# Output weights loaded raw into the cached keys' place at the end of attention, and no wait for stores between the stages

## The chip, the cores and the metric

The kernel runs on one core of one Trainium2 chip. Times are device microseconds (us) of one execution. Three runs of the kernel before gave 2304.72, 2308.65 and 2310.87 us, median 2308.65; the profile comes from a further execution.

## The reference, cut to what matters

64 sequences of 32 tokens, 512 wide. A page-cached attention (32 query heads, 8 key heads, head size 128, 16 pages of 32 cached keys each) is added to x, then three low-rank adapters, two of them with a full 512x512 weight. The adapters are chosen per sequence.

```
q, k, v = x Wq^T, x Wk^T, x Wv^T ; q, k = rope(rmsnorm(.))
k_all = [k_cache[block_table], k] ; v_all = [v_cache[block_table], v]
o = softmax(mask(q k_all^T / sqrt(D))) v_all
x = x + o Wo^T
x = x + x W1^T + b1 + (x A1^T) B1^T
x = x + (x B2^T) A2^T
x = x + x W3^T + b3 + 2 (x A3) B3
```

All matrices are float32. Each large product is made of three matmuls on high and low parts: ScalarE (ACT) casts the operand to its high part, VectorE (DVE) subtracts to get the low part, and TensorE (PE) computes high x high, low x high and high x low.

## The kernel before, in words

Three stages follow one another, each a block of five engine programs with a barrier of all engines at its end.

**project** makes q, k and v of all tokens and stores them to scratch in DRAM. **attend** works through 64 sequences of 8 key heads (a "unit" is one head of one sequence). SyncE (SP) issues the key loads of sequence b+1 while b is worked on: `load_keys` waits until the low parts of sequence b-1 are made, then issues 18 transfers. The first 8 sequences read keys from DRAM, while `sequence` copies the whole cache, 8 MB, into the on-chip tensor `kcache` in 8 parts of 1 MB (L730); the later sequences read their pages from `kcache` (L695). GpSimd (POOL) gathers the value rows, 4 gathers of 512 KB per sequence, one sequence ahead (L762), on a DMA queue of its own (q0; SP's is q1). DVE turns the finished output of a sequence in two halves (`turn_out`, L910) into the buffer `oT` (called e_vout in the profile), each after the store of the same half of the sequence before has landed, and SP stores each half to scratch (`store`, L710). The stores of the last two sequences come last in SP's program, and behind them SP waits until all have landed.

**finish** has 16 tiles of 128 tokens. For each it multiplies the attention output by the output weights in 8 chunks of 4 heads (12 matmuls of 512 columns per chunk, L1334), adds x, and runs the three adapter layers of the tile before between the chunks (`chain`, L1351 to L1376). In tile 0 the 32 pieces of the output weights (`woT`, 256 KB each) come through a ring of 5 stage buffers: SP loads one (L1149) when DVE has freed its place, ACT casts it into `woh` (L1234), DVE subtracts into `wol` (L1302), and PE waits for each piece. The attention outputs of a chunk (`o_raw`) are loaded two chunks ahead (L1142, L1153), cast (`split_high`, L1212) and subtracted (`split_low`, L1266). After chunk 1 of tile 0 DVE also does `set_up` (L1251 to L1259). The 8 pieces of the adapters' weights (`baseT`) go the same way in tile 1. The order of SP's program is written out by hand:

```
for p in loads_of(t, c):
    wait(sp, w_lo_ready, p - STAGES + 1)
    sp.dma_start(stage[:, p % STAGES, :], src)
```

Of the kernel before, what the change touches and what calls it, by code (L numbers as in the profile page):

```python
# [24 lines left out]
P = 128  # L25
# [30 lines left out]
X_PIECES = 8  # L56
X_STAGES = 4
# [33 lines left out]
class Early:  # L91


    def __init__(self, nc, ctx):
        def sb(name, shape, dt=F32):
            return ctx.enter_context(nc.sbuf_tensor("e_" + name, shape, dt))

        self.first_keys = sb("first_keys", [P, (NPP + 1 + REP) * HK * PSIZE])
        self.first_blocks = self.first_keys[:, :].rearrange("d (j h s) -> d j h s", h=HK, s=PSIZE)
        self.seqlen_i = sb("seqlen_i", [P, BATCH], I32)  # L100
        self.seqlen = sb("seqlen", [P, BATCH])
        self.vrow = sb("vrow", [P, BATCH * CACHED // P], I32)
# [10 lines left out]
        self.rows_ready = ctx.enter_context(nc.semaphore("e_rows_ready"))  # L113

# [459 lines left out]
def attend(nc, ps, a, scratch, early):  # L574


    with ExitStack() as ctx:
# [29 lines left out]
        kcache = sb("kcache", [P, PAGES, HK, PSIZE])  # L607
# [26 lines left out]
        o_stored = [sem("o_stored0"), sem("o_stored1")]  # L634
# [41 lines left out]
        def _(sp):  # L676
# [54 lines left out]

            sp.dma_start(block_table[:, :], a["block_table"]).then_inc(block_table_loaded, 16)
# [285 lines left out]
def finish(nc, ps, a, scratch, out):  # L1018


    with ExitStack() as ctx:
# [6 lines left out]
        QUARTER = HQ // 8  # L1028
        CHUNKS = HQ // QUARTER
# [7 lines left out]
        bwl = sb("bwl", [P, 2, KT, HID], F32R)  # L1037
        o_raw = sb("o_raw", [P, 2, BPT, QUARTER, SEQ])
# [60 lines left out]

        def pieces_of(t, c):  # L1100
            if is_number(t, 0):
                return range(QUARTER * c, QUARTER * (c + 1))
            return {0: range(HQ, HQ + KT), 2: range(HQ + KT, PIECES)}.get(c, ()) if is_number(t, 1) else ()

        def loads_of(t, c):
            if is_number(t, 0):
                return range(QUARTER * c, QUARTER * (c + 1) if c + 1 < CHUNKS else HQ + KT)
# [24 lines left out]
        def o_chunk(t, c):  # L1132
            return scratch["o"][bass.ds(BPT * t, BPT), :, QUARTER * c:QUARTER * c + QUARTER, :]\
                .rearrange("b d h s -> d b (h s)")

# [4 lines left out]
        def _(sp):  # L1140
            for c in range(2):
                sp.dma_start(as_loaded(o_raw, c), o_chunk(0, c)).then_inc(o_loaded[c], 16)  # L1142

            def tile(t, par):
                for c in range(CHUNKS):
                    for p in loads_of(t, c):
                        wait(sp, w_lo_ready, p - STAGES + 1)
                        src = a["woT"][:, p, :] if p < HQ else a["baseT"][:, (p - HQ) // KT, p % KT, :]
                        sp.dma_start(stage[:, p % STAGES, :], src).then_inc(stage_loaded[p % STAGES], 16)  # L1149
                    if not (is_number(t, TILES - 1) and c + 2 >= CHUNKS):  # L1150
                        sp.wait_ge(o_lo_ready, CHUNKS * t + c + 1)
                        ahead = (t, c + 2) if c + 2 < CHUNKS else (t + 1, c + 2 - CHUNKS)
                        sp.dma_start(as_loaded(o_raw, c % 2), o_chunk(*ahead)).then_inc(o_loaded[c % 2], 16)  # L1153
# [53 lines left out]
        def _(act):  # L1207
            def split_high(t, c):
                n, par = CHUNKS * t + c, c % 2
                act.wait_ge(o_loaded[par], 16 * (CHUNKS // 2 * t + c // 2 + 1))  # L1210
                wait(act, o_used, n - 1)
                act.copy(oh[:, par, :, :].rearrange("d h (b s) -> d h b s", b=BPT),  # L1212
                         o_raw[:, par, :, :, :].rearrange("d b h s -> d h b s")).then_inc(o_hi_ready, 1)
# [34 lines left out]
        def _(dve):  # L1248
# [14 lines left out]
            def split_low(t, c):  # L1263
# [3 lines left out]
                                  o_raw[:, par, :, :, :].rearrange("d b h s -> d h b s"),  # L1267
# [30 lines left out]
            def tile(t, par):  # L1298
                for c in range(CHUNKS):
                    for p in pieces_of(t, c):  # L1300
                        dve.wait_ge(w_hi_ready, p + 1)
                        dve.tensor_tensor(piece(p, False), stage[:, p % STAGES, :],  # L1302
# [92 lines left out]
def build(nc, a, out):  # L1395
# [6 lines left out]
    with nc.psum_tensor("banks", [P, 8, 512], F32) as ps:  # L1402
        with ExitStack() as ctx:
            early = Early(nc, ctx)
            project(nc, ps, a, scratch, early)
            attend(nc, ps, a, scratch, early)
        finish(nc, ps, a, scratch, out)
# [72 lines left out]
```

## Time and profile before

| | before |
|---|---|
| median of 3 runs (2304.72 to 2310.87) | 2308.65 us |
| profiled execution, its time | 2311.04 us |
| its span in the trace | 2309.2 us |
| mean granted TensorE clock | 0.991 |
| PE busy | 2255.6 us (98%) |
| DVE / ACT / POOL busy | 1628.2 / 1540.2 / 922.9 us |
| DMA, mean over the span | 214 GB/s |

Times in rows are microseconds from the start of the span. A line such as L1334 is a line of the kernel before; "SPq" rows are transfers issued by SP, whose duration is that of the issue alone; in brackets behind a row stand the idle time ahead of it and what ended it. Since PE is busy 98% of the span, the places to look at are the few in which it is not.

### The profile page before, as it was taken

To read this page: it belongs to the slowest core of one execution; us is meant where nothing else is said; L and a number is where in the kernel's file an instruction comes from. 1 tells how busy PE (TensorE), PEld (TensorE's weight loads), DVE (VectorE), ACT (ScalarE), POOL (GpSimd) and SP (SyncE) were. 2 spreads that over 40 slices of the span, in tenths; PEclk is the share of its full clock that TensorE was granted. 3 is DMA by queue.
4 is the path that set the end of the run, shared out by engine and by line. 5 is a ranking of instruction groups with operands and counts; after the bars stand their busy time and mean duration, and the time that the engine had idled before them with its cause. 6 is when DMAs were issued, how large, how long until landed. Compare 5 with 4: busy or idle time off the path is not lost. (4 is left out here: it accounts for less than half of the span.)

```text
span 2309.2 us, 51980 instructions
## 1 busy us (share of the span) xinstructions
PE 2255.6 (98%) x15334; PEld 2010.9 (87%) x15334; DVE 1628.2 (71%) x2913; ACT 1540.2 (67%) x4297; POOL 922.9 (40%) x947
## 2 busy tenths in 40 slices
PE   9999999998998999999999999999978999999998
PEld 7888888887998999999999999999966777777776
DVE  6799999964887888888888888888865222222222
ACT  4788888865886888888888888888854222222222
POOL 1233323312443444444444444444424444444443
PEclk9999999999999999999999999999989999999999
DMA  5344433446997999999989899999956333333331
GB/s 196 93 141 125 137 115 113 137 139 232 350 369 258 312 308 311 309 302 318 307 302 314 295 317 309 301 311 311 312 171 209 96 101 95 95 100 98 92 101 59
DMA packets 422575, 494.27 MB, mean 214 GB/s; under 512 B 39605, under 2 KB 343269, under 8 KB 420072
## 3 DMA queue, kind: packets, MB, share of 16 engines
q1 hardware_dynamic: 376744, 346.16, 46.6%
q0 software_dynamic: 45760, 147.31, 18.9%
q8 instruction: 26, 0.43, 0.1%
q14 instruction: 45, 0.37, 0.0%
HBM read 289.90 MB, written 88.08 MB: 164 GB/s over the span
## 5 line engine op out<-in xcount | busy, mean ns | idle before, releaser
L984 PE MATMUL banks<-a_v,a_probsT 128*128 128x128 f32 x4096 | 545.2, 276 | 9.5 <-ACT a_probsT L830 5.2
L984 PEld LDWEIGHTS banks<-a_v,a_probsT 128*128 128x128 f32 x4096 | 501.0, 193 | 11.0 <-ACT a_probsT L830 6.0
L864 DVE CUSTOM_DVE_ANT_0 a_probs<-banks,a_mask 128x544 f32<-128x544 f32 x512 | 371.0, 725 | 127.4 <-PE banks L953 124.1
L821 ACT ACTIVATE a_probs<-a_probs,a_nmax 128x544 f32<-128x544 f32 x512 | 385.5, 753 | 38.3 <-DVE a_nmax L864 38.2
L830 ACT COPY a_probsT<-banks 128x512 f32<-128x512 f32 x448 | 262.6, 586 | 131.9 <-PE banks L963 110.7
L951 PE MATMUL banks<-a_kqhi 128*128 128x272 f32 x1024 | 339.7, 332 | 6.6 <-DVE a_nmax L864 6.3
L762 POOL DMA_INDIRECT a_v<-in_v_rows,a_vrow_now x248 | 279.8, 1128 | 98.1 <-issue 98.1
L1195 POOL DMA_INDIRECT f_down<-in_down,f_down_now x192 | 216.6, 1128 | 244.4 <-PE banks L1376 194.6
L963 PE MATMUL banks<-e_ident,a_probs 128*128 128x128 f32 x2048 | 308.4, 273 | 0.0
L544 PE MATMUL banks<-p_wh,p_xh 128*128 128x512 f32 x768 | 299.1, 389 | 2.0 <-DVE p_wl L410 1.4
L544 PE MATMUL banks<-p_wl,p_xh 128*128 128x512 f32 x768 | 298.8, 389 | 0.0
L544 PE MATMUL banks<-p_wh,p_xl 128*128 128x512 f32 x768 | 298.8, 389 | 0.0
L953 PE MATMUL banks<-a_kqhi,a_kqlo 128*128 128x272 f32 x1024 | 297.7, 291 | 0.0
L952 PE MATMUL banks<-a_kqlo,a_kqhi 128*128 128x272 f32 x1024 | 295.9, 289 | 0.0
L317 POOL TENSOR_TENSOR p_rinv<-p_mean_sq,p_minus_half 128x8 f32<-128x8 f32 x80 | 134.6, 1683 | 340.0 <-DVE p_mean_sq L474 340.0
L1334 PE MATMUL banks<-f_woh,f_oh 128*128 128x512 f32 x512 | 227.3, 444 | 24.2 <-DVE f_wol L1302 21.6
L776 POOL COPY a_probs_new<-a_probs 128x128 f32<-128x128 f32 x128 | 37.1, 290 | 527.1 <-ACT a_probs L821 527.1
L963 PEld LDWEIGHTS banks<-e_ident,a_probs 128*128 128x128 f32 x2048 | 245.7, 141 | 0.0
L854 DVE TENSOR_TENSOR a_kqlo<-a_kqraw,a_kqhi 128x672 fp32r<-128x672 f32 x256 | 220.2, 860 | 10.3 <-ACT a_kqhi L813 10.2
L360 ACT ACTIVATE p_xstage<-banks 128x128 f32<-128x128 f32 x640 | 174.8, 321 | 76.9 <-PE banks L544 75.8
L1212 ACT CAST f_oh<-f_o_raw 128x512 fp32r<-128x512 f32 x128 | 79.7, 622 | 218.9 <-PE banks L1334 203.4
L854 DVE TENSOR_TENSOR a_kqlo<-e_first_keys,a_kqhi 128x672 fp32r<-128x672 f32 x256 | 218.1, 852 | 0.3 <-ACT a_kqhi L813 0.3
(131 smaller groups left out, 4513.0 us busy)
## 6 DMA issues: line engine op xcount, KB each, us to landing
a_kqraw<-a_kcache SPq DMA_DIRECT2D x448, 128.0 KB
e_first_keys<-a_kcache SPq DMA_DIRECT2D x432, 128.0 KB
q_scratch<-p_xstage SPq DMA_DIRECT2D x128, 256.0 KB, 2.8
o_scratch<-e_vout SPq DMA_DIRECT2D x128, 256.0 KB
f_o_raw<-o_scratch SPq DMA_DIRECT2D x128, 256.0 KB, 2.8
e_first_keys<-q_scratch SPq DMA_DIRECT2D x32, 512.0 KB
a_kqraw<-q_scratch SPq DMA_DIRECT2D x32, 512.0 KB
p_wraw<-in_w_all SPq DMA_DIRECT2D x11, 1024.0 KB, 5.3
```

Of the source, the lines that this page charges most:

```text
L544: last = pe.matmul(ps[:, n % BANKS, :], x_part[:, t // X_TILES, kt, cols], w_part[:, c, kt, :], start=(kt == 0 and x_part is xh and w_part ...
L762: pool.indirect_dma_start(v[:, par, j, :], None, a["v_rows"], bass.IndirectOffsetOnAxis(ap=rows[:, j:j + 1], axis=0)).then_inc(v_loaded[pa ...
L821: act.activation(probs[:, n % SLOTS, :], probs[:, n % SLOTS, :], ACT.Exp, bias=nmax[:, n % RING:n % RING + 1], scale=-1.0, accum_out=sums[ ...
L830: act.copy(probsT[:, par, :, :].rearrange("k j q -> k (j q)"), ps[:, turn_bank(n), :])\
L854: dve.tensor_tensor(kqlo[:, n % RING, :].rearrange("d (j s) -> d j s", s=PSIZE), kqraw[par][:, :, n % HK, :], kqhi[:, n % RING, :].bitcast ...
L864: dve.tensor_tensor_reduce(probs[:, n % SLOTS, :].rearrange("q (a k) -> q a k", a=2), ps[:, 0:2, 0:HALF_KEYS], mask[:, (n // HK) % 2, :].r ...
L951: pe.matmul(out, kqhi[:, slot, q_cols], kqhi[:, slot, keys], start=True, stop=False)
L952: pe.matmul(out, kqhi[:, slot, q_cols], kqlo[:, slot, keys], start=False, stop=False)
L953: last = pe.matmul(out, kqlo[:, slot, q_cols], kqhi[:, slot, keys], start=False, stop=True)
L963: last = pe.transpose(ps[:, turn_bank(n), P * j:P * j + P], probs[:, n % SLOTS, P * j:P * j + P], ident[:, :])
L984: last = pe.matmul(ps[:, OUT_BANK + n % HALF_HEADS, out_cols(half)], probsT[:, par, j, :], v[:, b_par, j, D * (n % HK):D * (n % HK) + D], ...
L1334: last = pe.matmul(ps[:, par, :], o_part[:, c % 2, h, :], w_part[:, QUARTER * c + h, :], start=(c == 0 and h == 0 and o_part is oh and w_p ...
```

## The change

The output weights are no longer loaded in `finish`. `kcache` and `wol` are placed at the right end of the on-chip memory, 64 KB per partition each, so that they cover the same bytes. When the keys of the last sequence have been copied out of `kcache`, SP loads the raw output weights there in 8 chunks of 1 MB: three after `sequence(62)`, five after `sequence(63)`. The attention outputs of chunks 0 and 1 of tile 0 are loaded into the key buffer of the even sequences once sequence 62 is done with it. In `finish`, ACT and DVE read these places directly, DVE subtracting in place, and the stage ring (now 4 buffers) serves `baseT` alone. SP no longer waits for the last stores at the end of `attend`, but in `finish`, ahead of the `baseT` loads of tile 0's last chunk. The diff, cut to its core:

```diff
-        kcache = sb("kcache", [P, PAGES, HK, PSIZE])
+        kcache = ctx.enter_context(nc.sbuf_tensor("a_kcache", [P, PAGES, HK, PSIZE], F32, side="right"))
...
+        handover.wo = kcache[:, :, :, :].rearrange("p g h s -> p (g h s)").rearrange("p (h n) -> p h n", h=HQ)
+        handover.first_o = early.first_keys[:, 0:2 * BPT * QUARTER * SEQ]\
+            .rearrange("d (u b h s) -> d u b h s", u=2, b=BPT, h=QUARTER)
...
+            def load_wo(first, end):
+                for c in range(first, end):
+                    heads = slice(QUARTER * c, QUARTER * c + QUARTER)
+                    sp.dma_start(handover.wo[:, heads, :], a["woT"][:, heads, :]).then_inc(handover.wo_loaded[c], 16)
+            def load_first_o():
+                sp.wait_ge(kq_lo_ready, HK * (BATCH - 1))
+                for stored in o_stored:
+                    sp.wait_ge(stored, 16 * BPT)
+                for c in range(2):
+                    sp.dma_start(handover.first_o[:, c, :, :, :].rearrange("d b h s -> d b (h s)"),
+                                 o_chunk(scratch, 0, c)).then_inc(handover.first_o_loaded[c], 16)
...
             sequence(BATCH - 2, 0, kcache)
+            sp.wait_ge(kq_loaded[1], 16 * (NPP + 2) * BATCH // 2)
+            load_wo(0, 3)
             sequence(BATCH - 1, 1, kcache)
+            load_first_o()
+            load_wo(3, O_CHUNKS)
             for b in (BATCH - 2, BATCH - 1):
                 for half in range(HALVES):
                     store(b, half)
-            for half in range(HALVES):
-                sp.wait_ge(o_stored[half], 16 * BATCH)
...
-        STAGES = 5
+        STAGES = 4
-        stage = sb("stage", [P, STAGES, HID])
-        woh = sb("woh", [P, HQ, HID], F32R)
-        wol = sb("wol", [P, HQ, HID], F32R)
+        wol = ctx.enter_context(nc.sbuf_tensor("f_wol", [P, HQ, HID], F32R, side="right"))
...
+        def raw(p):
+            return handover.wo[:, p, :] if p < HQ else stage[:, (p - HQ) % STAGES, :]
...
-            for c in range(2):
-                sp.dma_start(as_loaded(o_raw, c), o_chunk(0, c)).then_inc(o_loaded[c], 16)
...
+                    if is_number(t, 0) and c == CHUNKS - 1:
+                        for stored in handover.o_stored:
+                            sp.wait_ge(stored, 16 * BATCH)
                     for p in loads_of(t, c):
-                        wait(sp, w_lo_ready, p - STAGES + 1)
-                        src = a["woT"][:, p, :] if p < HQ else a["baseT"][:, (p - HQ) // KT, p % KT, :]
-                        sp.dma_start(stage[:, p % STAGES, :], src).then_inc(stage_loaded[p % STAGES], 16)
+                        if p - HQ >= STAGES:
+                            sp.wait_ge(w_lo_ready, p - STAGES + 1)
+                        sp.dma_start(stage[:, (p - HQ) % STAGES, :], a["baseT"][:, (p - HQ) // KT, p % KT, :])\
+                          .then_inc(stage_loaded[(p - HQ) % STAGES], 16)
                     if not (is_number(t, TILES - 1) and c + 2 >= CHUNKS):
-                        sp.wait_ge(o_lo_ready, CHUNKS * t + c + 1)
+                        if not (is_number(t, 0) and c < 2):
+                            sp.wait_ge(o_lo_ready, CHUNKS * t + c + 1)
...
                     for p in pieces_of(t, c):
-                        act.wait_ge(stage_loaded[p % STAGES], 16 * (p // STAGES + 1))
-                        act.copy(piece(p, True), stage[:, p % STAGES, :]).then_inc(w_hi_ready, 1)
+                        if p < HQ:
+                            act.wait_ge(handover.wo_loaded[p // QUARTER], 16)
+                        else:
+                            act.wait_ge(stage_loaded[(p - HQ) % STAGES], 16 * ((p - HQ) // STAGES + 1))
+                        act.copy(piece(p, True), raw(p)).then_inc(w_hi_ready, 1)
```

SP's program from the value loads of sequence 63 to the first loads of `finish`, before (a row in brackets waits for the semaphores named; x6 is six times the same row; L710 are the stores):

```order
L704 DMA a_v_new<-v_scratch 32x2x128 [waits a_seq_done]
L704 DMA a_v_new<-v_scratch 32x2x128 x3
L710 DMA o_scratch<-e_vout 128x512 [waits a_oT_ready] x6
L577 UNCONDITIONAL_BRANCH [waits a_o_stored1,a_o_stored0]
L1139 UNCONDITIONAL_BRANCH [waits barrier_Pool_Activation_PE_DVE_SP_release]
L1142 DMA f_o_raw<-o_scratch 128x4x128 x2
L1149 DMA f_stage<-in_woT 128x512 x4
L1153 DMA f_o_raw<-o_scratch 128x4x128 [waits f_o_lo_ready]
```

and in the changed kernel, from the same place (L761 loads output weights, L769 the first attention outputs, L735 are the stores; L1198 and L1192 load o_raw and baseT in `finish`):

```order
L729 DMA a_v_new<-v_scratch 32x2x128 [waits a_seq_done]
L729 DMA a_v_new<-v_scratch 32x2x128 x3
L761 DMA a_kcache<-in_woT 128x2048 [waits e_kq_loaded1]
L761 DMA a_kcache<-in_woT 128x2048 x2
L735 DMA o_scratch<-e_vout 128x512 [waits a_oT_ready] x2
L769 DMA e_first_keys<-o_scratch 128x4x128 [waits h_o_stored1,h_o_stored0,a_kq_lo_ready]
L769 DMA e_first_keys<-o_scratch 128x4x128
L761 DMA a_kcache<-in_woT 128x2048 x5
L735 DMA o_scratch<-e_vout 128x512 [waits a_oT_ready] x4
L599 UNCONDITIONAL_BRANCH
L1182 UNCONDITIONAL_BRANCH [waits barrier_Pool_Activation_PE_DVE_SP_release]
L1198 DMA f_o_raw<-o_scratch 128x4x128 x2
```

Between the value loads and the last four stores eight loads of 1 MB and two of 256 KB now stand in SP's program, and the wait for the last stores has gone from ahead of the barrier.

ACT's program at the start of `finish`, before:

```order
L1206 UNCONDITIONAL_BRANCH [waits barrier_Pool_Activation_PE_DVE_SP_release]
L1212 CAST f_oh<-f_o_raw 128x512 [waits f_o_loaded0]
L1234 CAST f_woh<-f_stage 128x512 [waits f_stage_loaded0]
L1234 CAST f_woh<-f_stage 128x512 [waits f_stage_loaded1]
L1234 CAST f_woh<-f_stage 128x512 [waits f_stage_loaded2]
L1234 CAST f_woh<-f_stage 128x512 [waits f_stage_loaded3]
L1212 CAST f_oh<-f_o_raw 128x512 [waits f_o_loaded1]
L1234 CAST f_woh<-f_stage 128x512 [waits f_stage_loaded4]
```

and in the changed kernel:

```order
L1251 UNCONDITIONAL_BRANCH [waits barrier_Pool_Activation_PE_DVE_SP_release]
L1260 CAST f_oh<-e_first_keys 128x512 [waits h_first_o_loaded0]
L1285 CAST f_woh<-a_kcache 128x512 [waits h_wo_loaded0] x4
L1260 CAST f_oh<-e_first_keys 128x512 [waits h_first_o_loaded1]
L1285 CAST f_woh<-a_kcache 128x512 [waits h_wo_loaded1] x4
L1260 CAST f_oh<-f_o_raw 128x512 [waits f_o_used,f_o_loaded0]
```

The casts of the weights now wait once for each chunk of four pieces, on transfers issued in the stage before.

## Rows read from the trace of the kernel before

**Rows 1.** Windows by stage: busy us of each engine (instructions), PE clock, DMA share, GB/s.

```profile
534.00:1705.00 1171.00, 1154.80 (x10401) 1135.90 (x10405) 1000.27 (x2109) 979.53 (x1984) 509.10 (x571) 0.99 0.91 306
1705.00:1757.00 52.00, 30.34 (x113) 20.56 (x106) 31.96 (x51) 25.31 (x42) 23.90 (x26) 0.80 0.81 254
```

**Rows 2.** Waits from 1705 to 1757: us in total, times, longest us.

```profile
PE banks L1334 <- DVE f_wol L1302: 21.6, 8, 13.9
...
ACT f_woh L1234 <- DMA f_stage<-in_woT: 16.2, 16, 3.4
```

**Rows 3.** Timeline, attention to finish: start, duration, line, operation, x, [idle before <- releaser].

```profile
1704.65 0.73 PE L997 MATMUL banks<-a_v_new,a_probsT_new 32*128 32x128 f32 x16
1719.28 0.77 PE L1334 MATMUL banks<-f_woh,f_oh 128*128 128x512 f32 x1 [13.90 <-DVE f_wol L1302]
...
1707.61 0.92 SPq L710 DMA_DIRECT2D o_scratch<-e_vout  x2
1710.79 0.95 SPq L1142 DMA_DIRECT2D f_o_raw<-o_scratch  x2
...
1706.87 1.30 DVE L910 STREAM_TRANSPOSE e_vout<-a_o_out 128x512 f32<-128x512 f32 x2
```

**Rows 4.** Timeline in tile 0: ACT casts, DVE subtractions and set_up.

```profile
1726.37 2.56 ACT L1234 CAST f_woh<-f_stage 128x512 fp32r<-128x512 f32 x4 [1.31 <-DMA f_stage<-in_woT]
...
1725.52 1.34 DVE L1251 MEMSET f_up<- 64x1536 f32 x1 [0.38 <-issue]
...
1727.68 0.30 DVE L1259 TENSOR_SCALAR f_down_row<-f_down_adapter,f_partition 128x192 int32<-128x192 int32 x1
...
1728.52 2.48 DVE L1302 TENSOR_TENSOR f_wol<-f_stage,f_woh 128x512 fp32r<-128x512 f32 x4
...
1753.12 2.89 DVE L1302 TENSOR_TENSOR f_wol<-f_stage,f_woh 128x512 fp32r<-128x512 f32 x4 [0.18 <-ACT f_woh L1234]
...
1757.14 0.69 DVE L1315 TENSOR_TENSOR f_x_now<-f_x_in,banks 128x512 f32<-128x512 f32 x1 [0.52 <-PE banks L1334]
```

**Rows 5.** Timeline in tile 1: PE's wait; the chain's last chunk.

```profile
1762.31 0.50 PE L1334 MATMUL banks<-f_woh,f_oh 128*128 128x512 f32 x1 [1.86 <-DVE f_ol L1266]
...
1792.63 5.49 PE banks L1334 x24
```

**Rows 6.** SP at the barrier from project to attend: last store, first transfer.

```profile
533.19 0.33 SPq L280 DMA_DIRECT2D v_scratch<-e_vout  x1
533.92 0.30 SPq L732 DMA_DIRECT2D a_block_table<-in_block_table  x1
```

**Rows 7.** SP's first store of sequence 61, the next after the value loads of 63.

```profile
1679.68 0.59 SPq L710 DMA_DIRECT2D o_scratch<-e_vout  x1
```

**Rows 8.** DMA queues from 1680 to 1688: packets, MB, share of 16 engines.

```profile
q0 software_dynamic: 497, 1.77, 61.9%
q1 hardware_dynamic: 550, 0.63, 22.0%
```

**Rows 9.** Windows: DMA with 1 MB loads (635); PE's clock after the handover.

```profile
635.00:640.00 5.00, 5.00 (x46) 5.00 (x45) 4.50 (x11) 4.21 (x10) 2.75 (x5) 1.00 1.01 401
1710.00:1715.00 5.00, 0.00 (x0) 0.00 (x0) 0.62 (x1) 0.62 (x1) 3.59 (x7) 0.51 0.61 168
1725.00:1730.00 5.00, 2.77 (x13) 1.99 (x12) 4.43 (x11) 3.04 (x6) 1.95 (x1) 1.00 0.51 175
```

**Rows 10.** A store behind key loads: SP's issue, and DVE's wait for its landing.

```profile
703.21 0.38 SPq L710 DMA_DIRECT2D o_scratch<-e_vout  x1
...
709.76 0.71 DVE L910 STREAM_TRANSPOSE e_vout<-a_o_out 128x512 f32<-128x512 f32 x1 [6.32 <-DMA o_scratch<-e_vout]
```

**Rows 11.** The gathers' DMA queue from 690 to 692, beside a 1 MB load.

```profile
q0 software_dynamic: 73, 0.30, 37.1%
```

**Rows 12.** Sequence 63: PE's first value product; DVE's first transpose of sequence 62.

```profile
1691.18 1.06 PE L984 MATMUL banks<-a_v,a_probsT 128*128 128x128 f32 x8
...
1696.79 0.70 DVE L910 STREAM_TRANSPOSE e_vout<-a_o_out 128x512 f32<-128x512 f32 x1
```

More of the change, by code:

```diff
@@ L56 @@
 X_PIECES = 8
+QUARTER = HQ // 8
+O_CHUNKS = HQ // QUARTER
 X_STAGES = 4
@@ L113, in __init__, with sem, o_chunk @@
         self.rows_ready = ctx.enter_context(nc.semaphore("e_rows_ready"))
+class Handover:
+    def __init__(self, nc, ctx):
+        def sem(name):
+            return ctx.enter_context(nc.semaphore("h_" + name))
+        self.wo = None
+        self.first_o = None
+        self.o_stored = [sem("o_stored0"), sem("o_stored1")]
+        self.wo_loaded = [sem(f"wo_loaded{c}") for c in range(O_CHUNKS)]
+        self.first_o_loaded = [sem(f"first_o_loaded{c}") for c in range(2)]
+def o_chunk(scratch, t, c):
+    return scratch["o"][bass.ds(BPT * t, BPT), :, QUARTER * c:QUARTER * c + QUARTER, :]\
+        .rearrange("b d h s -> d b (h s)")
 def project(nc, ps, a, scratch, early):
@@ L571, in _, with attend @@
             over_pairs(pe, body)
-def attend(nc, ps, a, scratch, early):
+def attend(nc, ps, a, scratch, early, handover):
     with ExitStack() as ctx:
@@ L1015, in _, with finish @@
             over_units(pe, step, 3)
-def finish(nc, ps, a, scratch, out):
+def finish(nc, ps, a, scratch, handover, out):
     with ExitStack() as ctx:
@@ L1026, in sem @@
             return ctx.enter_context(nc.semaphore("f_" + name))
-        QUARTER = HQ // 8
-        CHUNKS = HQ // QUARTER
+        CHUNKS = O_CHUNKS
         G = BPT * RANK
-        STAGES = 5
+        STAGES = 4
         GATHERS = BPT + 1
-        stage = sb("stage", [P, STAGES, HID])
-        woh = sb("woh", [P, HQ, HID], F32R)
-        wol = sb("wol", [P, HQ, HID], F32R)
+        wol = ctx.enter_context(nc.sbuf_tensor("f_wol", [P, HQ, HID], F32R, side="right"))
         bwh = sb("bwh", [P, 2, KT, HID], F32R)
         bwl = sb("bwl", [P, 2, KT, HID], F32R)
+        woh = sb("woh", [P, HQ, HID], F32R)
+        stage = sb("stage", [P, STAGES, HID])
         o_raw = sb("o_raw", [P, 2, BPT, QUARTER, SEQ])
@@ L1098, in piece, with o_source @@
             return (bwh if high else bwl)[:, (p - HQ) // KT, p % KT, :]
+        def raw(p):
+            return handover.wo[:, p, :] if p < HQ else stage[:, (p - HQ) % STAGES, :]
+        def o_source(t, c):
+            return handover.first_o[:, c, :, :, :] if is_number(t, 0) and c < 2 else o_raw[:, c % 2, :, :, :]
         def pieces_of(t, c):
@@ L1209, in split_high @@
                 n, par = CHUNKS * t + c, c % 2
-                act.wait_ge(o_loaded[par], 16 * (CHUNKS // 2 * t + c // 2 + 1))
+                if is_number(t, 0) and c < 2:
+                    act.wait_ge(handover.first_o_loaded[c], 16)
+                else:
+                    act.wait_ge(o_loaded[par], 16 * (CHUNKS // 2 * t + c // 2))
                 wait(act, o_used, n - 1)
                 act.copy(oh[:, par, :, :].rearrange("d h (b s) -> d h b s", b=BPT),
-                         o_raw[:, par, :, :, :].rearrange("d b h s -> d h b s")).then_inc(o_hi_ready, 1)
+                         o_source(t, c).rearrange("d b h s -> d h b s")).then_inc(o_hi_ready, 1)
             def chain(t, c):
@@ L1301, in tile @@
                         dve.wait_ge(w_hi_ready, p + 1)
-                        dve.tensor_tensor(piece(p, False), stage[:, p % STAGES, :],
+                        dve.tensor_tensor(piece(p, False), raw(p),
                                           piece(p, True).bitcast(F32), ALU.subtract).then_inc(w_lo_ready, 1)
@@ L1401, in build @@
     }
-    with nc.psum_tensor("banks", [P, 8, 512], F32) as ps:
+    with ExitStack() as whole:
+        ps = whole.enter_context(nc.psum_tensor("banks", [P, 8, 512], F32))
+        handover = Handover(nc, whole)
         with ExitStack() as ctx:
@@ L1405, in build @@
             project(nc, ps, a, scratch, early)
-            attend(nc, ps, a, scratch, early)
-        finish(nc, ps, a, scratch, out)
+            attend(nc, ps, a, scratch, early, handover)
+        finish(nc, ps, a, scratch, handover, out)
 def lay_out(x, itok_Bx16_0_63, itok_B_207_1644, itok_B_6_15, itok_B_3_7, itok_B_0_23, L0_cond_Wq, L0_cond_Wk,
```

12 lines of the change are left out of this document (5 added, 7 removed).

## The prediction

> **What bounds the kernel now.** First the windows by stage [rows 1]. In attention PE is busy 1154.8 of 1171 us; nothing to gain there. In the 52 us from its end to the end of tile 0 of the last stage PE is busy 30.3 us, at a mean clock of 0.80. The waits of that stretch [rows 2] say for what: PE waits 21.6 us in 8 waits for DVE's low parts of the output weights, the longest 13.9 us; behind DVE stands ACT, and ACT waits 16.2 us for weight loads. The timeline [rows 3] shows the long wait: PE ends attention at 1705.4, DVE's last two transposes run from 1706.87 to 1708.17, SP issues the last two stores until 1708.53, and its next transfer comes at 1710.79, behind their landing and the barrier. Only then do the first loads start, and PE begins at 1719.28. From there tile 0 lasts until DVE adds x at 1757.14 [rows 4]: a pace set by 256 KB loads and a ring of five buffers. In tile 1 PE waits 1.86 us once more for DVE [rows 5], which was held up by the adapters' weights.
>
> **The change, part by part.** Let S be the moment at which the engines start in the last stage.
>
> (a) The barrier without the landing. From project to attention nobody waits for stores ahead of the barrier: last issue ends at 533.52, next transfer at 533.92, so 0.4 us [rows 6]. Left alone, S would be 1708.53 + 0.4 = 1708.9.
>
> (b) The loads stand ahead of the last stores in SP's queue. SP issues the first weight load where its first store of sequence 61 stood, 1679.7 [rows 7]. From 1680 on the DMA engines have to move, before the stores of sequence 62: what they moved before, 1.77 MB of value gathers and 0.63 MB of SP's queue [rows 8]; 8.39 MB of weights; 0.52 MB of attention outputs. Together 11.31 MB. Where 1 MB loads from DRAM ran beside gathers, the engines gave 401 GB/s at a share of 1.01 [rows 9]; so 28.2 us, until 1708.2. DVE may overwrite its output buffer for sequence 63 only when the stores of 62 have landed. That a store waits behind what SP issued ahead of it is seen once: issued at 703.21 behind a batch of key loads, it released DVE at 709.76, after 6.3 us of idling [rows 10]. So the two stores (0.26 MB, 0.65 us each) are moved by 1708.85 and 1709.5. For the landing behind the last byte I take 0.6 us, an estimate: the last store took 1708.53 to 1710.79 less 0.4 for the barrier, 1.9 us, of which 0.65 is data and the rest (1.2) is start and end; a queued one hides the start. Hence DVE's transposes start at 1709.5 instead of 1706.87 and end at 1710.8, SP's last issue ends at 1711.3, **S = 1711.7**. The bounds: 1708.9 if nothing is held up, and, at the 306 GB/s that attention averages [rows 1], 37.0 us, stores from 1717.0, S = 1720.5.
> A rule speaks for less speed than 401. The Trainium skill, "DMA: Bandwidth & Descriptors", Specifications, gives about 358 GB/s of DRAM per core; by that the sum would be 3.4 us worse. The trace does not agree for five microseconds of it, but has no stretch of 20 us with nothing but such loads.
>
> (c) The value gathers of sequence 63 now share the engines with the weights. Beside a 1 MB load the gathers moved 0.30 MB in 2 us [rows 11]; their 1.77 MB take 11.8 us, until 1691.8, and PE wants them at 1691.18 [rows 12]. PE is late by 0.6 us, bounds 0 (before, they had landed by 1688) and 17 (served last, see below). It costs nothing: DVE's wait in (b) ends 2.6 us later anyway. The stores of 61 stand behind three weight loads, which by the same shares leave at about 1692 to 1693; DVE wants the place at 1696.79 [rows 12], so they are hidden with 3 us to spare.
>
> (d) Tile 0 without loads. ACT's casts follow each other at 0.647 us (four in 2.56), DVE's subtractions at 0.60 (four in 2.48), and set_up takes 2.5 us, with 0.38 ahead of it [rows 4]. The order on both: one chunk of outputs, then per chunk four weight pieces and the next outputs. DVE's 10th operation ends at S + 0.65 + 9 x 0.647 + 0.69 = S + 7.2, set_up at S + 10.1, the last piece, the 40th, at S + 10.1 + 30 x 0.60 = S + 28.1. ACT's 40th cast ends at S + 0.62 + 39 x 0.647 = S + 25.9, ahead of what DVE needs. Before, the last piece ended at 1756.01 and the addition began 1.1 later, so it is now at S + 29.2 = 1740.9, against 1757.14: **16.2 us gained**. PE needs 12 x 0.229 = 2.75 us a chunk at full clock (24 matmuls in 5.49 [rows 5]) against 3.0 of DVE, so DVE sets the pace. PE's clock: it was 1.00 until 1710, then at half (1.2 GHz) while PE stood still, and full again (2.4 GHz) by 1725 [rows 9]. PE will now start at S + 2.0 = 1713.7 after 8 us of idling, at half clock again, and does a chunk in 5.5 us. For two chunks this leaves it some 4 us behind; it gets back 2.9 in set_up and 0.25 in each of six chunks. I take nothing for it, with 3 us as the other bound.
>
> (e) Tile 1. The adapters' weights are issued when chunk 6 is ready, some 6 us ahead of their use, not between weight loads. DVE then needs 3.7 us from the addition to the low part that PE waits for (0.6 + 4 x 0.60 + 0.69). PE has a chunk of 2.75 us and the transposes of `chain` to do meanwhile, for which I take some 0.5; the wait shrinks from 1.86 to about 0.5: **1.3 us gained** (bounds 0 and 1.9). Four buffers instead of five, subtracting in place, and the wait for the stores, moved ahead of loads 20 us after they were issued: nothing, since in each case work of DVE lies in between; if it didn't, a load late by some tenths would show in tile 1.
>
> **Sum:** 16.2 + 1.3 = 17.5 us. The profiled execution, 2311.04 us with a span of 2309.2, becomes 2293.5 and 2291.7. It lies 2.4 above the median, against which I forecast: 2308.65 - 17.5 = **2291.2 us**.
>
> **The rivals.**
> A. The stores of 62 are not held up. Then S = 1708.9, 2.8 us more: 2288.4. Against it stands the late store at 703.21 [rows 10]; for it, that only key loads in small pieces were ahead of that one, not 1 MB loads. Chance 0.15. The Trainium skill, "DMA: Bandwidth & Descriptors", Queues, rings and completion order, says that each engine takes a ring's descriptors in order, though a later one may finish first; by that A would gain tenths at most, and no row here shows the order itself.
> B. The loads run slower than 401 GB/s. At 350, between the two rows, 11.31 MB take 32.3 us, S = 1715.8, 2295.3; at 306, 2300.0, and there the stores of 61 would land about when DVE wants their place. For it: the attention outputs come in small pieces (a head's 32 columns of 4 heads, 512 bytes), and no row shows 28 us of such loads; against it, the 401 of [rows 9] with gathers beside. Chance 0.17. The page's 358 GB/s of (b) would be this rival at 31.6 us, 2294.6.
> C. PE becomes the bound of tile 0 because its clock stays at half. Before, its mean in this stretch was 0.80 [rows 1]. Two more chunks at half clock make PE end 3 to 5 us later: 2294 to 2296. If all eight run so, 96 x 0.457 = 43.9 us, the addition comes at S + 46, 1758: 2308. Against: full clock from 1725 to 1730 with PE busy 2.77 of 5 us [rows 9]. Chance 0.07.
> D, the other side: the gathers of 63 are starved. If the engines serve SP's queue first, the values land only with the last weights, at 1708.2, 17.0 us too late, PE ends attention as much later, S = 1725.9: still 2305.4. At 306 GB/s they land at 1717.0, S = 1734.7, the addition at 1763.9: 2314.1, slower. It decides at 1711.5 (1691.18 + 20.3): landing behind that, the change loses. Against it: 37% of the engines' time for the gathers beside a load [rows 11]. Chance 0.04.
> E. Nothing moves: chunks wait for weights that have not landed. It needs weights that land over 20 us after S. Chance 0.01.
>
> **How the numbers follow.** The forecast as worked out has 0.56. Low end 2287.0: A, with ACT's pace alone in tile 0 (1.5 less). High end 2298.0: B down to about 325 GB/s, or C with two to three chunks more. Outside are D, E, and the ends of B and C, under 0.2. A measurement can tell 0.3%, 6.9 us, from no change. Faster by more: forecast, A, nearly all of B and most of C, 0.94. Within: D and the worst of B and C, 0.04. Slower: the worst of D, 0.02.
>
> **What would show each step.** The stretch from PE's last attention matmul to the first of the last stage: 8 us instead of 13.9. The transposes at the end wait 2 to 3 us for a store, the first transfer of SP comes at 1711 to 1713, the DMA share is about 1 from 1680 to 1709 at 390 to 410 GB/s. ACT has no DMA wait in tile 0; the addition of x is at S + 29. Wrong would be: a wait of PE for a_v over 1 us, a wait of DVE for a store inside sequence 63, or tile 0 longer than 31 us.

## The result and the profile after

The changed kernel took **2294.29 us** (median of 6 runs, 2290.05 to 2297.19) beside 2310.24 us of the kernel before on the same chip (6 runs, 2304.72 to 2312.16): ratio 0.9931, 95% interval [0.9917, 0.9945], so 16.0 us less (12.7 to 19.2). The forecast was 2291.2 and 17.5 less. Run again later, unaltered, it gave 2295.48 us (12 runs) beside 2309.12 (25 runs). The two medians lie 13.6 us apart; the ratio on record is 0.9951 [0.9935, 0.9968], that is 11.3 us less (7.4 to 15.0).

The profiled execution of the changed kernel took 2290.05 us, span 2288.2; that of before 2311.04, near the top of its runs. The two traces thus differ by 21 us, more than the change is worth. To take the difference apart one needs a moment ahead of which the engines' programs are the same: **K**, the end of SP's last value load of sequence 63. K is 1679.64 before, just ahead of the store of [rows 7], and 1672.04 after. In 14 profiles of all kernels of this study K lies between 1672.0 and 1683.7, in no order of kernels: that is the spread ahead of the change. (Only the places of the buffers differ ahead of K. The twelve profiles with the new places have K at 1677.1 on average, the two with the old ones at 1679.64 and 1681.20; an effect of 3 us or less there cannot be told from the spread.) From K to the end of the span the kernel before took 629.56 us, the changed one 616.16 and, in a second profile, 617.26: **13.4 and 12.3 us gained**. The second comparison of medians holds both values; the first, from 12.7 up, holds the 13.4 alone.

The windows by stage (columns: stretch, length, busy us of PE, PE's weight loads, DVE, ACT, POOL with their instructions, PE clock, DMA share, GB/s):

```profile
534.00:1698.00 1164.00, 1150.34 (x10384) 1131.93 (x10383) 999.67 (x2108) 979.00 (x1984) 508.65 (x571) 0.99 0.93 313
1698.00:1741.00 43.00, 31.69 (x139) 24.30 (x138) 34.98 (x60) 27.48 (x51) 19.77 (x26) 0.84 0.58 181
```

The stretch that took 52 us, with PE busy 30.3 [rows 1], takes 43 with PE busy 31.7. SP's timeline around the handover (start, duration, line, operation):

```profile
1672.09 1.53 SPq L761 DMA_DIRECT2D a_kcache<-in_woT  x3
1673.66 3.40 SPq L735 DMA_DIRECT2D o_scratch<-e_vout  x2
1677.18 1.12 SPq L769 DMA_DIRECT2D e_first_keys<-o_scratch  x2
1678.34 9.10 SPq L761 DMA_DIRECT2D a_kcache<-in_woT  x5
1691.31 13.82 SPq L735 DMA_DIRECT2D o_scratch<-e_vout  x4
1705.53 1.00 SPq L1198 DMA_DIRECT2D f_o_raw<-o_scratch  x2
```

The last store's issue ends at 1705.13 and the next transfer comes at 1705.53: the barrier is 0.4 us, as forecast. The DMA engines meanwhile, in windows of 5 us:

```profile
1672.00:1677.00 5.00, 5.00 (x46) 5.00 (x45) 4.51 (x10) 4.55 (x9) 2.73 (x3) 1.00 0.97 346
...
1682.00:1687.00 5.00, 4.17 (x44) 3.84 (x44) 3.35 (x6) 3.21 (x7) 0.29 (x1) 1.00 1.00 385
...
1692.00:1697.00 5.00, 5.00 (x47) 5.00 (x45) 2.23 (x6) 2.82 (x7) 0.30 (x1) 1.00 1.01 419
1697.00:1702.00 5.00, 2.09 (x28) 1.62 (x26) 1.75 (x4) 0.00 (x0) 0.00 (x0) 0.93 0.99 407
```

Their share is about 1 (0.97 to 1.09) for 30 us, and the six windows from 1672 to 1702 average 393 GB/s. From 1672 to 1704, so from K until DVE has been released, they moved (packets, MB, share):

```profile
q1 hardware_dynamic: 3024, 10.06, 80.4%
q0 software_dynamic: 552, 2.00, 16.6%
```

What waited for these transfers, on PE and on DVE, and how PE then began the last stage:

```profile
1685.63 0.49 PE L1026 MATMUL banks<-a_v,a_probsT 128*128 128x128 f32 x2 [0.82 <-DMA a_v<-in_v_rows,a_vrow_now]
1709.52 0.80 PE L1385 MATMUL banks<-f_woh,f_oh 128*128 128x512 f32 x1 [10.35 <-POOL f_ident L83]
```

```profile
1703.45 1.32 DVE L952 STREAM_TRANSPOSE e_vout<-a_o_out 128x512 f32<-128x512 f32 x2 [2.82 <-DMA o_scratch<-e_vout]
```

PE waited 0.82 us for values, DVE 2.82 us for the stores of sequence 62. S, the start of the last stage, is taken as ACT's first cast there, 1705.55. PE starts 4.0 us after it, not 2.0, and what it waits for is new: the identity that POOL builds, behind five loads that POOL has to issue first:

```profile
1706.00 0.60 POOL L1219 DMA_DIRECT2D f_up_adapter<-in_adapter_by_tile  x1 [10.41 <-POOLq L599]
...
1709.17 0.29 POOL L83 TENSOR_SCALAR_AFFINE_SELECT f_ident<-f_ident 128x128 f32<-128x128 f32 x1 [0.16 <-POOL f_ident L81]
...
1715.33 0.18 POOL L1231 COPY f_up_now<-f_up_row 64x3 int32<-64x3 int32 x1 [5.86 <-DVE f_down_row L1310]
```

DVE in tile 0, from the end of `set_up` to the addition of x (in the rows left out between them it has no gap):

```profile
1714.96 0.31 DVE L1310 TENSOR_SCALAR f_down_row<-f_down_adapter,f_partition 128x192 int32<-128x192 int32 x1
1715.82 0.69 DVE L1317 TENSOR_TENSOR f_ol<-f_o_raw,f_oh 128x512 fp32r<-128x512 f32 x1 [0.56 <-ACT f_oh L1260]
...
1735.80 0.69 DVE L1366 TENSOR_TENSOR f_x_now<-f_x_in,banks 128x512 f32<-128x512 f32 x1 [0.76 <-PE banks L1385]
```

The addition comes at S + 30.25, K + 63.76, where it was at K + 77.50 [rows 4]: 13.7 us gained up to here. Tile 1 gives 1.3 more (from the addition to the start of the chain's first row of 24 matmuls behind it, at 1792.63 in [rows 5] and at 1769.97 now: 34.17 us for 35.49), and the 14 tiles behind lose 0.12 each, 1.7 in all: 13.4. The chain in two neighbouring tiles, 35.19 us apart, where the same rows of before were 35.08 apart (14 tiles alike):

```profile
1910.77 5.55 PE banks L1385 x24
...
1945.96 5.55 PE banks L1385 x24
```

### The profile page after: what moved, and what is told of

It reads as the page before. It is cut to its first block and busy times, and to the rows that moved or that the text cites. A ratio compares the mean times of both kernels' runs of the same rounds, so it can differ in the third digit from the quotient of the medians.

```text
span 2288.2 us, 51956 instructions
## 1 busy us (share of the span) xinstructions
PE 2249.7 (98%) x15334; PEld 2006.7 (88%) x15334; DVE 1625.9 (71%) x2913; ACT 1537.9 (67%) x4297; POOL 918.6 (40%) x947
## 5 line engine op out<-in xcount | busy, mean ns | idle before, releaser
L1260 ACT CAST f_oh<-f_o_raw 128x512 fp32r<-128x512 f32 x126 | 78.5, 623 | 213.6 <-PE banks L1385 213.2
```

## The experiments

Twelve runs were made: nine of the changed kernel with the edit shown, one of the changed kernel unaltered, and two that start from the kernel before. Three of them (changed again, pause, three edits) have 10 to 12 times each; the other nine ran once, and each is read from that one profile. What one profile is worth: in the six with the change's order on SP and its barrier, S - K goes from 32.87 to 34.89, and in four of them that have the short copy (changed, changed again, pause, identity first with pause) span - K goes from 615.72 to 617.50. Profiles are compared by S - K, by the addition of x, by tile 1 (as above) and by what is left of the span from K on:

| | S - K | addition - S | tile 1 | steady tile | span - K |
|---|---|---|---|---|---|
| before | | | 35.49 | 35.08 | 629.56 |
| changed | 33.51 | 30.25 | 34.17 | 35.20 | 616.16 |
| changed, again | 34.89 | 29.93 | 34.15 | 35.20 | 617.26 |
| wait back | 35.13 | 29.23 | 40.28 | 35.20 | 622.92 |
| stores ahead | 30.83 | 29.99 | 34.16 | 35.20 | 613.24 |
| identity first | 34.72 | 29.13 | 40.55 | 35.20 | 622.64 |
| all loads first | 42.22 | 30.20 | 34.15 | 35.20 | 624.86 |
| outputs late | 35.27 | 29.13 | 39.21 | 35.20 | 621.81 |
| pause | 32.87 | 30.41 | 34.16 | 35.20 | 615.72 |
| identity first, pause | 34.64 | 30.40 | 34.14 | 35.20 | 617.50 |
| three edits | 28.95 | 30.66 | 34.16 | 35.20 | 612.02 |
| places swapped | 33.35 | 33.06 | 34.15 | 35.20 | 618.90 |
| before, placement | | | 34.12 | 35.20 | 630.92 |
| before, wait away | | | 34.84 | 35.08 | 626.71 |

**The order of stores and loads.** Two edits, one each way. First all eight weight loads ahead of the stores of sequence 61 (the last five stood behind them):

```diff
-            load_wo(0, 3)
+            load_wo(0, O_CHUNKS)
             sequence(BATCH - 1, 1, kcache)
             load_first_o()
-            load_wo(3, O_CHUNKS)
```

> The changed kernel with all eight weight loads ahead of the stores of sequence 61. Theory (a store waits for what SP's queue holds ahead of it): the stores of 61 land about 27 us behind K instead of before K + 18, DVE's first transpose of sequence 62 waits some 8 us for them and PE stands still meanwhile; the stores of 62 in turn are free, so the last stage starts at about K + 39 us instead of K + 33.5. Rival (stores pass the loads): no such wait, start at K + 31 to K + 33.5.

DVE's row in sequence 63:

```profile
1707.20 0.71 DVE L951 STREAM_TRANSPOSE e_vout<-a_o_out 128x512 f32<-128x512 f32 x1 [9.68 <-DMA o_scratch<-e_vout]
```

The stores of 61, issued at 1683.82 behind 8 MB, released DVE only at 1707.20, 9.68 us late, and S came 8.7 us later, at K + 42.2 where K + 39 was expected. Of these 3.2 us, 1.7 are the longer wait; the rest was not told apart. Then the stores of 62 ahead of the last two loads:

```diff
             load_first_o()
-            load_wo(3, O_CHUNKS)
-            for b in (BATCH - 2, BATCH - 1):
-                for half in range(HALVES):
-                    store(b, half)
+            load_wo(3, 6)
+            for half in range(HALVES):
+                store(BATCH - 2, half)
+            load_wo(6, O_CHUNKS)
+            for half in range(HALVES):
+                store(BATCH - 1, half)
```

> The changed kernel with only six weight loads ahead of the stores of sequence 62, and the last two between the stores of 62 and 63. Theory (DVE's last transposes wait for stores queued behind weights): the wait of 2.8 us goes, start at K + 30.7 us instead of K + 33.5, addition of x 2.8 us earlier. Rival 1 (the stores were late for another reason): no change. Rival 2 (the last two loads come too late for tile 0): the start is earlier, but ACT waits for weights and the addition stays at K + 63.8.

DVE's wait at the end of attention is gone (0.04 us), and S comes at K + 30.83, 2.7 us earlier. A store does wait behind the 1 MB loads that SP issued ahead of it, and in the change this costs what step (b) said. Rival A is out.

**The wait for the last stores**, put back ahead of the barrier:

```diff
+            for half in range(HALVES):
+                sp.wait_ge(o_stored[half], 16 * BATCH)
```

> The changed kernel with the wait for the last stores put back ahead of the barrier. Counted from K, the end of SP's value loads of sequence 63: in the changed kernel the engines start the last stage at K + 33.5 us and DVE adds x at K + 63.8. Theory (the landing of the last stores was on the path, 1.9 us): start at K + 35.4, addition at K + 65.7. Rival (it was hidden, since the queue is busy anyway): K + 33.5 and K + 63.8 again.

and taken away alone from the kernel before, to stand ahead of tile 0's last chunk:

```diff
             for half in range(HALVES):
-                sp.wait_ge(o_stored[half], 16 * BATCH)
...
+                    if is_number(t, 0) and c == CHUNKS - 1:
+                        for stored in o_stored:
+                            sp.wait_ge(stored, 16 * BATCH)
```

> The kernel before with only the wait for the last stores moved behind the barrier. Theory: the engines start 0.4 us after SP's last issue instead of 2.3, and everything in the last stage comes 1.9 us sooner: start at K + 29.3 us instead of K + 31.15, addition at K + 75.6 instead of K + 77.5. Rival (the first loads then queue behind the stores and PE starts when it did): start sooner, addition unchanged.

From the last store's issue to the next transfer it was 2.26 us before and 0.40 without the wait; it is 2.23 with the wait put back. So the wait is worth 1.8 us at the barrier. In span - K the kernel before gained 2.9 without it, of which 0.6 lies in tile 1. The run with the wait back lost 6.8 us, but not as expected: the addition came at K + 64.4, 0.6 later and not 1.9, since tile 0 was 1.0 us shorter, and 6.1 us were lost in tile 1, far behind the wait. The chain of waits of that run says where:

```profile
1718.42 0.32 DVE f_down_row L1312
1718.73 0.05 issue
1718.79 18.64 POOL f_up_now L1233
...
1744.31 3.36 DMA f_up<-in_up,f_up_now
1747.67 0.02 issue
1747.69 0.03 ACT f_downT L1272
```

A copy of 64x3 numbers on POOL takes 18.64 us where it takes 0.18 otherwise. The gathers of the adapters wait for it, ACT waits 7.62 us for the last of them in tile 1, PE for ACT. This had no place in any theory, and two more runs, made for other reasons, showed it too.

**The identity first.** `build_identity` ahead of POOL's five loads:

```diff
+            build_identity(pool, ident, ident_ready)
             pool.dma_start(up_adapter[:, :, :], a["adapter_by_tile"]).then_inc(consts_loaded, 16)
...
-            build_identity(pool, ident, ident_ready)
```

> The changed kernel with POOL building the identity ahead of its five loads, so that PE, which waits for the identity, starts 2 us sooner (S + 2.2 us instead of S + 4.0; S is the start of the last stage). Theory (DVE's subtractions and set_up set the pace of tile 0): the addition of x stays at S + 30 us, at most 0.4 us sooner. Rival (PE's late and slow start is what the end of tile 0 hangs on): S + 28.4 us.

PE started at S + 2.1, as the prediction had assumed for the change, and the addition came at S + 29.13, 1.1 us sooner, where at most 0.4 was expected. But tile 1 took 40.55 us: the copy again, 18.65 us.

**The first outputs late**, loaded in the last stage:

```diff
-            load_first_o()
             load_wo(3, O_CHUNKS)
...
+            for c in range(2):
+                sp.dma_start(handover.first_o[:, c, :, :, :].rearrange("d b h s -> d b (h s)"),
+                             o_chunk(scratch, 0, c)).then_inc(handover.first_o_loaded[c], 16)
```

> The changed kernel with the attention outputs of chunks 0 and 1 of tile 0 loaded at the start of the last stage, into the same place. Theory (every engine of tile 0 waits for the first outputs): ACT starts 2.9 us after S, the addition of x moves from S + 30.3 to S + 33 us. Rival (the wait is hidden by POOL's identity and set_up): S + 30.3 to S + 31.

Here SP reached the last stage at K + 32.13 and ACT started 3.1 us behind: a load and its landing that the early load saves. The addition came 32.3 us behind SP's arrival, where 33 was expected. The queue in attention was shorter by 0.52 MB, and S moved by 1.8 only. The copy took 18.65 us here as well, tile 1 39.21.

**What holds the copy up.** DVE and POOL of this last pattern, in the run with the identity first (DVE, then POOL):

```profile
1721.49 0.30 DVE L1310 TENSOR_SCALAR f_down_row<-f_down_adapter,f_partition 128x192 int32<-128x192 int32 x1
1721.72 0.68 DVE L1317 TENSOR_TENSOR f_ol<-f_o_raw,f_oh 128x512 fp32r<-128x512 f32 x1
1722.32 2.48 DVE L1353 TENSOR_TENSOR f_wol<-a_kcache,f_woh 128x512 fp32r<-128x512 f32 x4
```

```profile
1721.86 18.65 POOL L1231 COPY f_up_now<-f_up_row 64x3 int32<-64x3 int32 x1 [6.05 <-DVE f_down_row L1310]
1740.45 0.18 POOL L1233 COPY f_down_now<-f_down_row 128x12 int32<-128x12 int32 x1
```

DVE's next subtraction starts 0.14 us ahead of POOL's copy, and from there DVE subtracts without a gap until it waits for PE ahead of the addition. In that wait the copy ends. In the changed kernel DVE stood still for 0.56 us at 1715.27, waiting for ACT, and the copy fell into this gap. Of the eight profiles of kernels with the change's loads and no pause (below), five have such a gap and a copy of 0.18 us, three have no gap and a copy of 18.6. Whether there is a gap goes with ACT's third cast of outputs, which waits for PE's first chunk: it starts at S + 9.2 or later in the five and at S + 8.6 or earlier in the three. In the kernel before the gaps come sooner, since DVE waits for weights every few us, and the copy takes 3.60. The Trainium skill, "SBUF — State Buffer", Who interferes with whom, says that a DVE instruction with two inputs in SBUF contends with a POOL instruction that reads SBUF, and that this contention is an exclusive lock. The trace agrees that the two exclude each other, and shows more than a wait for one instruction: with the subtractions back to back (0.6 us apart) the copy is held through all 31 of them.

One line tests it: DVE waits, behind `set_up`, until POOL's copies are made.

```diff
                 dve.wait_ge(own_ready, 16)
+                dve.wait_ge(row_now_ready, 2)
```

> One wait more on DVE, behind the setting up in tile 0, until POOL has made its two small copies. Theory (the copy is what costs tile 1 its 5 to 6 us): the copy of 64x3 int32 takes 0.2 us in every execution, DVE loses some 0.5 us there, from the addition of x in tile 0 to chunk 7 of tile 1 it is 34.2 us and never 39 to 41, and the median is 2290 to 2291.5, 3 to 4 us under that of the changed kernel in this call. Rival (the long copy is a consequence of something else that is late, or the spread has another source): median as the changed kernel's, within 1 us.

and the same with the identity first:

> The identity ahead of POOL's loads, as in the run that had tile 1 in 40.55 us, and the pause on DVE. Theory (the copy and not the order of POOL's work cost that run its 6 us): copy 0.2 us, tile 1 back to 34.2 us from the addition of x to chunk 7, addition of x 29.1 to 29.8 us behind ACT's first cast. Rival (the identity ahead of the loads makes constants and gathers late): tile 1 stays at 39 to 41 us though the copy is short.

```profile
1717.11 0.18 POOL L1231 COPY f_up_now<-f_up_row 64x3 int32<-64x3 int32 x1 [6.05 <-DVE f_down_row L1310]
```

With the pause the identity-first kernel has a copy of 0.18 us and a tile 1 of 34.14, not 40.55; the two kernels differ in nothing but the pause. The copy is the cause of the long tile 1, not the order of POOL's work. The addition is at S + 30.40 with the identity first and at S + 30.41 without, so PE's start at S + 2.1 or S + 4.6 does not matter here, and the 1.1 us of the identity-first run came from DVE having no gap and shorter subtractions.

The other half of the expectation fell: the pause alone gave 2294.96 us (10 runs; ratio 0.9943 [0.9926, 0.9960]) where 2290 to 2291.5 was expected, the unaltered kernel beside it 2295.48:

> The changed kernel once more, unaltered, beside the next two on the same chip. Theory (a small copy on POOL, 64x3 int32, is held up while DVE subtracts without a pause, and whether it is held up for 0.2 us or for 18.6 us falls by chance from run to run): its times fall into two groups some 5 to 6 us apart, near 2290 and near 2296, as the six known ones of 2290.05, 2290.75, 2294.03, 2294.55, 2297.10 and 2297.19 us hint; median 2294. Rival (the spread is the usual one of this kernel): times spread evenly, as those of the kernel before from 2304.7 to 2312.2.

Its 12 times, 2289.2 to 2301.88, show no two groups, and both its profiles have the short copy. In the profiles it is K that spreads: the one at 2301.24 us (with the pause) has K at 1683.68, the one at 2290.05 (unaltered) at 1672.04, while their span - K differ by 0.4 us. How often the long copy comes in the changed kernel stays open; two profiles show it never.

**Three edits together**: stores ahead, identity first, pause.

> The stores of sequence 62 ahead of the last two loads, the identity ahead of POOL's loads, and the pause, together. Theory: 2.8 us from the stores, 0.6 to 1.1 us from the identity, both in full since the copy is no longer held up: 3.4 to 3.9 us under the kernel with the pause alone, so a median of 2286.5 to 2288. Rival (the stores and the identity buy nothing at the end, since the gathers of the adapters set tile 1): median within 1 us of the kernel with the pause.

Median 2293.16 us (10 runs), ratio 0.9940 [0.9922, 0.9958]: 2.3 us under the changed kernel beside it, inside both intervals, and not the 2286.5 to 2288 that was expected. From K on the one profile has 612.02 us, 4.7 less than the mean (616.7) of the two of the changed kernel and 3.7 under the lowest of the four alike. The gain shows in the trace and cannot be told in the medians. It lies ahead of S (K + 28.95): the addition came at S + 30.66, so the identity gave nothing.

**The placement alone**, on the kernel before (weights and outputs loaded as before):

```diff
-        kcache = sb("kcache", [P, PAGES, HK, PSIZE])
+        kcache = ctx.enter_context(nc.sbuf_tensor("a_kcache", [P, PAGES, HK, PSIZE], F32, side="right"))
...
-        stage = sb("stage", [P, STAGES, HID])
-        woh = sb("woh", [P, HQ, HID], F32R)
-        wol = sb("wol", [P, HQ, HID], F32R)
+        wol = ctx.enter_context(nc.sbuf_tensor("f_wol", [P, HQ, HID], F32R, side="right"))
         bwh = sb("bwh", [P, 2, KT, HID], F32R)
         bwl = sb("bwl", [P, 2, KT, HID], F32R)
+        woh = sb("woh", [P, HQ, HID], F32R)
+        stage = sb("stage", [P, STAGES, HID])
```

> The kernel before with its tensors placed as in the changed one, nothing else. In the changed kernel's profile a tile of the last stage takes 35.20 us instead of 35.08, 14 times, with 396 instead of 391 ns for the matmuls of the low outputs with the high weights. Theory (the place of the tensors does it): 35.20 us and 396 ns here too, 1.7 us of the span. Rival (it is the run, or the store and load pattern): 35.08 us and 391 ns.

The steady tile takes 35.20 us. In the groups of instructions over 8 tiles of this run one row stands out, against 391 ns before:

```profile
L1334 PE MATMUL banks<-f_woh,f_ol 128*128 128x512 f32 x256 | 101.4, 396 | 0.0
```

32 such matmuls in a tile by 5 ns are 0.16 us. Which of the moved buffers it hangs on was tried once, with `oh` and `ol` in each other's place:

```diff
+        ol = sb("ol", [P, 2, QUARTER, P], F32R)
         oh = sb("oh", [P, 2, QUARTER, P], F32R)
-        ol = sb("ol", [P, 2, QUARTER, P], F32R)
```

> The changed kernel with the high and the low parts of the attention outputs (oh, ol) in each other's place, nothing else. The steady tile takes 35.20 us where it took 35.08, and the row that grew is that of the matmuls of woh with ol, 396 ns for 391. Theory (the cost hangs on where these two buffers lie): the tile changes by 0.05 us or more, up or down, and the rows of woh with ol and woh with oh change by 3 ns or more. Rival (it hangs on where woh or wol lies): tile 35.20 us, and the two rows at 396 and 440 ns as in the changed kernel. Up to the end of tile 1 nothing differs under either: from the last load of sequence 63 to the end of the span 615.5 to 617.5 us where the small copy on POOL takes 0.2 us, 621 to 623 where it takes 18.6.

Tile and rows stayed at 35.20 us, 396 and 440 ns: it does not hang on which of the two places each of these has. Which of `woh`, `wol` and the rest it is, and why, stays open. But this run took 2301.11 us and 618.90 from K on, where 615.5 to 617.5 was expected, and its tile 0 was 33.06 us long from S on, the only one over 31 among the kernels with the change's loads. POOL's row:

```profile
1717.37 3.29 POOL L83 TENSOR_SCALAR_AFFINE_SELECT f_ident<-f_ident 128x128 f32<-128x128 f32 x1 [0.16 <-POOL f_ident L81]
```

This instruction, the last of the identity's, takes 0.29 us in nine of the other profiles and 0.70 to 0.88 in four. Here it was held up as well, to DVE's next gap, 0.38 us long, ahead of `set_up` at 1720.88. PE started at S + 7.0, and there the chain of waits goes through PE alone up to the addition. So POOL sets tile 0's length once PE starts somewhere between 4.6 and 7.0 us behind S.

## Why the prediction came out as it did

The time lay in the range, and most of the gain came on the path that was forecast; its size was over-estimated, by the trace 13.4 us for 17.5. Term by term:

- **(a)** The barrier without landing, 0.4 us: measured 0.40.
- **(b)** S at K + 32.1: measured 33.5, 1.4 late; 32.9 to 34.9 in the six profiles that share the change's queue order. The mechanism held, at both ends (stores ahead, all loads first). The rate was 393 GB/s over 30 us where 401 was taken from one window of 5 us, which is 0.6 us of the 1.4. The bytes are another 0.6: the sum has 11.31 MB and the two stores of 62 behind them, 11.83 in all, and 12.06 were moved. SP's queue (q1) moved the 10.06 MB of the sum; the value gathers (q0) moved 2.00 MB, not 1.77, which had been read from 1680 on; from K on, at 1679.64, the kernel before has 1.88. The last 0.2 us stay open. The Trainium skill, "DMA: Bandwidth & Descriptors", Specifications, has a limit of about 358 GB/s of DRAM per core, by which the prediction weighed a slower case; the trace does not agree here, with 393 over 30 us. The Trainium skill, "DMA: Bandwidth & Descriptors", Measured, has 425 GB/s for a 16 MB load issued from GpSimd by a core that streams alone; the trace comes near, with 419 in its fastest window.
- **(c)** Values late by 0.6 us, hidden: measured 0.82, hidden. Rival D is out. With all loads first it was 0.72.
- **(d)** The addition at S + 29.2: 30.25. Without the gap of DVE, three runs gave 29.13 to 29.23. That this meets the working from rows 4 is in part luck: in the run with the wait back the last piece ends at S + 27.8, not 28.1, and the addition comes 1.5 behind it, not 1.1. What failed is "For two chunks this leaves it some 4 us behind" with nothing taken for it. PE's start at S + 2.0 left out POOL, which issues five loads of some 0.55 us before the identity, so that PE stood still for 10.35 us and not 8; and PE ran its first chunk, 12 matmuls from 1709.52 to 1714.81, at half clock. ACT's third cast of outputs waited 4.25 us for it, and DVE 0.56 for ACT. The rest of the 1.05 us is DVE's subtractions at 691 ns on average where the run with the wait back has 678, 39 of them: 0.5 us.
- **(e)** Tile 1, 1.3 us: measured 1.3, but what ended PE's wait there had been read wrongly. The chain of waits of the kernel before goes through the attention outputs, not through the adapters' weights:

```profile
1755.66 5.23 DMA f_o_raw<-o_scratch
```

```profile
1760.70 0.69 DVE L1302 TENSOR_TENSOR f_bwl<-f_stage,f_bwh 128x512 fp32r<-128x512 f32 x1 [0.99 <-ACT f_bwh L1234]
1761.56 0.69 DVE L1266 TENSOR_TENSOR f_ol<-f_o_raw,f_oh 128x512 fp32r<-128x512 f32 x1 [0.17 <-ACT f_oh L1212]
```

  This load was issued behind four loads of the adapters' weights, landed at 1760.89, and ACT's cast of it released DVE at 1761.56. DVE had waited 0.99 us for the adapters' weights ahead of it, but without that wait it would have stood waiting for the outputs. That the change shortened PE's wait is measured (0.65 us for 1.86, and 34.14 to 34.17 us for the tile in all its profiles with the short copy); that it did so by issuing the adapters' weights sooner is not shown, as the placement alone, with the loads as before, has 34.12 too, with its addition 1.0 us later (K + 78.5 for 77.5). And a term was missing: the new places of the buffers cost 1.7 us over 14 tiles, for which the prediction had no term. No row of before could price it.

1.4 + 1.05 + 1.7 = 4.1 = 17.5 - 13.4. Of the rivals B, the slower loads, was nearest: the rate cost 0.6 us, where B had 4.1. C did not come: the granted clock was 0.50 from 1710 to 1715 and 1.00 from 1715 to 1720. That the first comparison of medians gave 16.0 and not 13.4 is within its interval; the measured 2294.29 lies 3.1 over the forecast, half of it because before stood at 2310.24 there, 1.6 above the median that the forecast started from. That the medians came within 1.5 us of the forecast gain is thus better than the working deserved: by the trace three steps were off by 1.05 to 1.7 us, all to the same side, and the nearness of the first comparison is luck.

## What to carry to other kernels

A load moved ahead in a queue shares it with the stores that free the next buffer: put stores whose landing someone waits for ahead of loads that have time. When an engine is made to run without gaps, look at who used the gaps: here a 0.2 us copy on POOL became one of 18.6 us and gave back 5 to 6 us of 13 in three variants; one wait in the right place undid it in the one of them where it was tried. And take two traces apart from a moment that the change can't touch, when the spread ahead of it (12 us here) is as large as the gain.

## What the runs showed of the hardware

- POOL's copy with input in SBUF does not get through between DVE subtractions that follow each other at 0.6 us; it took 0.18 us where DVE had a gap of 0.25 us or more, and 18.65 without one. `affine_select` was held likewise, 3.29 us for 0.29.
- Issuing a 1 MB load took SP 0.43 to 0.65 us as a rule, but the first one behind the two loads of attention outputs took 7.10 us (5.7 to 7.8 in all nine profiles with this order, so that the five loads of the timeline took 9.10). It is not the number of large loads under way: with all loads first, eight of them were issued in 4.39 us and the two loads of outputs behind them took 12.08; with the outputs late none of the eight took over 1.23. What fills up was not told apart.

```profile
1679.38 4.39 SPq L761 DMA_DIRECT2D a_kcache<-in_woT  x8
1683.82 1.70 SPq L735 DMA_DIRECT2D o_scratch<-e_vout  x2
1685.63 12.08 SPq L769 DMA_DIRECT2D e_first_keys<-o_scratch  x2
```

- PE's first chunk of the last stage, 12 matmuls, began at half clock (1.2 GHz) in both, but took 5.3 us in the changed kernel (until 1714.81) and 4.4 us in the run with the wait back (1712.97 to 1717.40), where full clock (2.4 GHz) was granted within the chunk. Each began 4.0 us behind S. ACT's third cast of outputs then came at S + 9.6 and S + 8.6, DVE had its gap in the first and none in the second, and the copy took 0.18 and 18.64 us: in this pair the chunk that was 0.9 us slower goes with a tile 1 that was 6 us shorter.
